# Early expert tiles before both expert stages, and the next attention's first input prepared inside the first

### Which function is being tuned?

```python
def ffn(x, Wg, W1, W2, W3):                    # 4096 tokens of 128, E = 8, H = 352
    scores = x @ Wg.T
    topk_scores, topk_idx = top_k(scores, 2)
    gate = silu(einsum('td,ehd->teh', x, W1)); up = einsum('td,ehd->teh', x, W2)
    y = einsum('teh,edh->ted', gate * up, W3)
    w = einsum('tke,tk->te', one_hot(topk_idx), topk_scores)
    return einsum('te,ted->td', w, y)
x = x + attn_a(layernorm(x), w_q, w_k, w_v1, w_v2)   # x: 8 sequences of 512 tokens, 1 head
x = x + ffn(layernorm(x), Wg, W1, W2, W3)
x = x + attn_b(layernorm(x), Q, K, V, W)             # 16 heads
x = x + ffn(layernorm(x), Wg, W1, W2, W3)            # the same weights as before
```

### Which lines change?

Attention A now routes sequences 0 to 6 only. It plans the 41 tiles of the first six sequences, by the function that attention B uses, ahead of its step NB + 1, and of sequence 6 it sends two groups of eight. The remaining six groups, all of sequence 7 and the plan of the late tiles go into f1, as they stood in f2. In both expert stages this late work is cut into smaller parts at other tiles: ranking is one operation per tile, the plan 14 parts at 14 tiles, the table comes at tile 31 instead of 20, and ScalarE and VectorE issue most of it ahead of their own tile work instead of behind it. Near f1's end, SyncE loads the first sequence's rows, GpSimd sums them, VectorE adds them to `x_tok` and computes the moments, and ScalarE normalises; attention B loses these operations for its first sequence and begins with the transposes. In the diff below, the 14 parts of `last_planned` hold the operations of `late_sizes`, `late_firsts` and `late_facts`; `last_placed` has the two multiplications and the two sums of `route_place`.

```diff
-SENT_THERE = 6
+APPLIED, DOUBLED, TURNED, SCORED, RANKED, COUNTED, PLANNED, TOLD, SENT = 3, 7, 8, 9, 10, 14, 17, 31, 13
+FETCHED = NT - 3
...
-def late_sizes(nc, dve, g, rt, rg):
-def late_firsts(nc, dve, g, rt):
-def late_facts(nc, dve, g, rt):
+def last_ranked(nc, dve, g, rt, rg, b, s):
+    step = s - RANKED
...
+    if step == 0:
+        dve.wait_ge(rg.lo_done, rg.lo["scores", b])
+        nc.vector.tensor_tensor(by4(rt.apart), other, this, ALU.subtract).then_inc(rt.ranking, 1)
+    if step == 1:
...
+    if step == 2:
...
+    if step == 3:
+        dve.wait_ge(rt.ranking, b * 3 + 3)
+        nc.vector.tensor_scalar(rt.taken[:, 0:QT * NE], rt.rank[:], float(NK), None, ALU.is_lt).then_inc(rt.taken_done, 1)
+        nc.vector.tensor_tensor(rt.chosen[:], rt.rank[:].unsqueeze(1).to_broadcast([P, NK, QT * NE]), g.choice[:],
+                                ALU.is_equal).then_inc(rt.placing, 1)
+def last_counted(nc, dve, g, rt, rg, b):
+    ring_filled(dve, rg, key)
...
+    nc.vector.tensor_tensor(rt.base[:, b + 1, :], bank[:, QT * NE:(QT + 1) * NE], rt.base[:, b, :],
+                            ALU.add).then_inc(rg.lo_done, 1)
+def last_placed(nc, dve, g, rt, b, s):
+    if s == COUNTED + 1:
...
+    if s == COUNTED + 2:
...
+def last_planned(nc, dve, g, rt, rg, s):
+    part = s - PLANNED
+    if part == 0:
...
+    if part == 13:
+        dve.wait_ge(step, 25)
+        nc.vector.tensor_tensor(rt.spread[:], g.ident[:].unsqueeze(1).to_broadcast([P, 3, P]),
+                                rt.fact[:].unsqueeze(2).to_broadcast([P, 3, P]), ALU.mult).then_inc(rt.spread_done, 1)
...
-def attention_a(nc, g, pl, ins):
+def attention_a(nc, g, pl, rt, ins):
+    def routed(b):
+        return 0 <= b < NB - 1
...
+        order += [("early", 0)] if s == NB + 1 else []
-    order += [("table", 0)]
...
@@ GpSimd of attention A @@
-                    for j in range(0, 6):
+                    for j in range(0, 6 if s - 3 < NB - 2 else rt.sent):
...
-                if live(s - 3):
+                if 0 <= s - 3 < NB - 2:
                     for j in range(6, NK * QT):
...
@@ TensorE of attention A @@
-            plan_tell(nc, pe, g, rt, rg)
+                if s == NB + 1:
+                    early_tell(nc, pe, g, rt, rg)
...
@@ VectorE of attention A @@
             for s in range(-1, NB + 3):
+                if s == NB + 1:
+                    plan_tiles(nc, dve, g, rt, rg, OLD, g.full_steps)
                 body(s)
-            plan_tiles(nc, dve, g, rt, rg, NB, g.steps)
-            plan_table(nc, dve, g, rg, pl)
+                if s == NB + 1:
+                    early_table(nc, dve, g, rg, pl)
...
@@ experts, SyncE @@
+                if out is None and i == FETCHED:
+                    for k in range(NY):
+                        sp.wait_ge(y_out[k], len(range(k, OLD_DONE, NY)) * 16)
+                    for k in range(NK):
+                        first = g.y_rows[k * CAP:k * CAP + T, :].rearrange("(p t) d -> p t d", p=P)
+                        sp.dma_start(g.yc[k][:], first).then_inc(g.yc_in, 16)
...
@@ experts, VectorE, in the order of one tile @@
+                if rt is not None and s < NT:
+                    last_ranked(nc, dve, g, rt, rg, last_seq, s)
+                    last_placed(nc, dve, g, rt, last_seq, s)
+                    last_planned(nc, dve, g, rt, rg, s)
                 i = s - 1
...
+                if rt is not None and s == SCORED:
+                    route_scored(nc, dve, g, rt, rg, last_seq)
+                if rt is not None and s == COUNTED:
+                    last_counted(nc, dve, g, rt, rg, last_seq)
+                if rt is not None and s == TOLD:
+                    plan_table(nc, dve, g, rg, pl)
                 i = s - 4
...
+                if out is None and s == NT:
+                    rows = g.x_tok[:, 0:QT, :]
+                    dve.wait_ge(g.yc_summed, 1)
+                    nc.vector.tensor_tensor(rows, rows, g.yc[0][:], ALU.add).then_inc(g.yc_added, 1)
+                    moments(nc, dve, g, g.coming, 0, g.yc_added, 1)
+                if out is None and s == NT + 2:
+                    shift(nc, dve, g, g.coming, 0)
...
@@ experts, GpSimd @@
-                for j in range(SENT_THERE, NK * QT):
+                for j in range(rt.sent, NK * QT):
                     route_scatter(nc, pool, g, rt, last_seq - 1, j)
...
+                if out is None and i == NT - 6:
+                    pool.wait_ge(g.yc_in, NK * 16)
+                    nc.gpsimd.tensor_tensor(g.yc[0][:], g.yc[0][:], g.yc[1][:], ALU.add).then_inc(g.yc_summed, 1)
+                if out is None and i == NT - 4:
+                    rstd(nc, pool, g, g.coming, 0)
...
@@ experts, ScalarE, after the tiles @@
+            if out is None:
+                act.wait_ge(g.yc_summed, 1)
+                normalise(nc, act, g, g.coming, 0, lambda t: g.yc[1][:, t, :])

...
@@ build @@
+            rt = Route(nc, half, "a_r", 2, pl, 2)
-            experts(nc, g, "f1", pl)
+            experts(nc, g, "f1", pl, rt=rt)
-            rt = Route(nc, half, "b_r", 1, pl)
+            rt = Route(nc, half, "b_r", 1, pl, 6)
```

More of the change, by code:

```diff
@@ L540, in __init__ @@
         self.buffers = buffers
+        self.sent = sent
         self.rows = [sb(f"rows{i}", [P, NK, QT, ROW], F32) for i in range(buffers)]
@@ L697, in route_place @@
         dve.wait_ge(rt.base_set, 1)
-    elif ("counts", b - 1) in rg.at:
+    else:
         dve.wait_ge(rg.lo_done, rg.lo["counts", b - 1])
@@ L805, in early_table @@
                             ALU.is_gt).then_inc(rg.lo_done, 1)
-def late_sizes(nc, dve, g, rt, rg):
-    per = lambda a: a.unsqueeze(2).to_broadcast([P, NE, CAP // P])
[L812 to L829, removed]
@@ L882, in attention_a @@
-def attention_a(nc, g, pl, ins):
+def last_ranked(nc, dve, g, rt, rg, b, s):
+    step = s - RANKED
+    other = rt.scores[:].rearrange("p (t j) -> p t j", t=QT).unsqueeze(2).to_broadcast([P, QT, NE, NE])
+    this = rt.scores[:].rearrange("p (t e) -> p t e", t=QT).unsqueeze(3).to_broadcast([P, QT, NE, NE])
+    by4 = lambda a: a[:].rearrange("p (t e) j -> p t e j", t=QT)
+    if step == 0:
+        dve.wait_ge(rg.lo_done, rg.lo["scores", b])
+        nc.vector.tensor_tensor(by4(rt.apart), other, this, ALU.subtract).then_inc(rt.ranking, 1)
+    if step == 1:
+        dve.wait_ge(rt.ranking, b * 3 + 1)
+        nc.vector.tensor_tensor(by4(rt.better), by4(rt.apart), g.bar[:].unsqueeze(1).to_broadcast([P, QT, NE, NE]),
+                                ALU.is_ge).then_inc(rt.ranking, 1)
+    if step == 2:
+        dve.wait_ge(rt.ranking, b * 3 + 2)
+        nc.vector.tensor_reduce(rt.rank[:], rt.better[:], AX.X, ALU.add).then_inc(rt.ranking, 1)
+    if step == 3:
[3 more added lines that the diff above has]
+                                ALU.is_equal).then_inc(rt.placing, 1)
@@ new lines, in last_counted @@
+def last_counted(nc, dve, g, rt, rg, b):
+    key = ("counts", b)
+    bank = rg.of(key)
+    ring_filled(dve, rg, key)
+    nc.vector.tensor_tensor(rt.place[:], bank[:, 0:QT * NE].rearrange("p (t e) -> p t e", e=NE),
+                            rt.base[:, b, :].unsqueeze(1).to_broadcast([P, QT, NE]), ALU.add).then_inc(rt.placing, 1)
+    nc.vector.tensor_tensor(rt.base[:, b + 1, :], bank[:, QT * NE:(QT + 1) * NE], rt.base[:, b, :],
+                            ALU.add).then_inc(rg.lo_done, 1)
@@ new lines, in last_placed @@
+def last_placed(nc, dve, g, rt, b, s):
+    rows = rt.rows[b % rt.buffers]
+    if s == COUNTED + 1:
+        dve.wait_ge(rt.placing, b * 5 + 2)
+        nc.vector.tensor_tensor(rt.of_score[:], rt.chosen[:], rt.scores[:].unsqueeze(1).to_broadcast([P, NK, QT * NE]),
+                                ALU.mult).then_inc(rt.placing, 1)
+        nc.vector.tensor_tensor(rt.of_place[:], rt.chosen[:],
+                                rt.place[:].rearrange("p t e -> p (t e)").unsqueeze(1).to_broadcast([P, NK, QT * NE]),
+                                ALU.mult).then_inc(rt.placing, 1)
+    if s == COUNTED + 2:
+        dve.wait_ge(rt.placing, b * 5 + 4)
+        nc.vector.tensor_reduce(rows[:, :, :, GATE], rt.of_score[:].rearrange("p k (t e) -> p k t e", e=NE), AX.X,
+                                ALU.add).then_inc(rt.placing, 1)
+        with nc.allow_low_precision(reason="sums of whole numbers below 2**24"):
+            nc.vector.tensor_reduce(rt.slot[b % rt.buffers][:],
+                                    rt.of_place[:].rearrange("p k (t e) -> p (k t) e", e=NE), AX.X,
+                                    ALU.add).then_inc(rt.slot_done, 1)
@@ new lines, in last_planned @@
+def last_planned(nc, dve, g, rt, rg, s):
+    part = s - PLANNED
+    step = rt.late_step
+    per = lambda a: a.unsqueeze(2).to_broadcast([P, NE, CAP // P])
+    each = lambda a: a[:].unsqueeze(1).to_broadcast([P, 3, NE])
+    kinds = lambda a: a[:].rearrange("p k g e -> p k (g e)")
+    if part == 0:
+        dve.wait_ge(rg.lo_done, rg.lo["counts", NB - 1])
```

(135 more changed lines are left out.)

36 lines of the change are left out of this document (4 added, 32 removed).

### Where does the old version spend its time?

One profiled execution on the slowest core, in us unless ns is written; L12 is line 12 of the kernel. 1 busy time (PEld: TensorE's weight loads), 2 busy tenths in 40 slices (PEclk: granted clock), 3 DMA queues, 4 the chain that ended last, 5 costly groups with the idle time before them and its releaser, 6 DMA issues. The chain is left out here.

```text
span 1331.6 us, 27482 instructions
## 1 busy us (share of the span) xinstructions
PE 1181.1 (89%) x7987; PEld 955.6 (72%) x7987; DVE 922.9 (69%) x2511; ACT 783.4 (59%) x2186; POOL 681.5 (51%) x886
## 2 busy tenths in 40 slices
PE   4998559999389999999999999999999996879993
PEld 3777459999267777777767767777776774769993
DVE  4987648778256676776767767767768664667876
ACT  3555434444167777777776776777766674524441
POOL 2266724444234554664665754755744655235444
PEclk9989579999689999999999999999999999999997
DMA  9981112221087666676776766766755762212234
GB/s 276 378 151 53 41 48 63 59 62 50 21 182 157 145 146 132 149 164 126 152 164 128 156 150 135 155 151 144 154 124 123 155 130 51 59 39 72 62 100 153
DMA packets 110366, 165.12 MB, mean 124 GB/s; under 512 B 40164, under 2 KB 67695, under 8 KB 110224
## 3 DMA queue, kind: packets, MB, share of 16 engines
q1 hardware_dynamic: 97360, 144.34, 47.8%
q0 software_dynamic: 8640, 16.93, 3.8%
q10 hardware_dynamic: 4224, 2.10, 0.5%
HBM read 26.59 MB, written 36.96 MB: 48 GB/s over the span
## 5 line engine op out<-in xcount | busy, mean ns | idle before, releaser
L1726 POOL TENSOR_TENSOR b_probs<-b_probs,b_recip 128x128 f32<-128x128 f32 (+3 forms) x512 | 354.8, 723 | 264.5 <-DVE b_recip L1949 263.8
L490 ACT ACTIVATE b_probs<-b_s_bank,b_neg_max 128x256 f32<-128x256 f32 (+3 forms) x512 | 265.7, 529 | 46.9 <-DVE b_neg_max L482 43.4
L482 DVE TENSOR_REDUCE b_neg_max<-b_s_bank 128x1 f32<-128x256 f32 (+3 forms) x512 | 219.7, 481 | 44.8 <-PE b_s_bank L474 44.5
L1573 POOL DMA_INDIRECT y_rows<-f_y_sb,f_dest x142 | 139.2, 980 | 196.6 <-DVE f_y_sb L1525 186.8
L1781 PE MATMUL b_s_bank<-b_stack 128*128 128x256 f32 (+3 forms) x1024 | 194.1, 332 | 6.9 <-DMA b_stack<-b_qk 4.4
L429 PE MATMUL b_ring<-ident,b_probs 128*128 128x128 f32 x1280 | 174.2, 274 | 5.2 <-ACT b_v L358 2.5
L358 ACT ACTIVATE b_pt<-b_ring 128x512 f32<-128x512 f32 (+1 forms) x192 | 94.3, 525 | 123.3 <-PE b_ring L429 123.3
L429 PEld LDWEIGHTS b_ring<-ident,b_probs 128*128 128x128 f32 x1280 | 144.9, 141 | 30.3 <-issue 6.8
L1483 ACT ACTIVATE f_hid_hi<-f_hid_bank 128x384 fp32r<-128x384 f32 x142 | 69.8, 492 | 164.0 <-PE f_hid_bank L1426 164.0
L1781 PEld LDWEIGHTS b_s_bank<-b_stack 128*128 128x128 f32 x1024 | 146.5, 190 | 25.1 <-issue 12.7
L499 PE MATMUL b_pv_bank<-b_pt,b_v 128*64 128x512 f32 (+3 forms) x1024 | 152.0, 439 | 1.3 <-ACT b_pt L358 1.3
(11 more groups left out here) (345 smaller groups left out, 2643.1 us busy)
## 6 DMA issues: line engine op xcount, KB each, us to landing
b_stack<-b_qk SPq DMA_DIRECT2D x128, 384.0 KB, 3.7
b_stack<-b_qk SPq DMA_DIRECT2D x128, 256.0 KB, 4.5
x_sorted<-a_blank SPq DMA_DIRECT2D x64, 260.0 KB, 5.7
b_stack<-b_qk SPq DMA_DIRECT2D x128, 128.0 KB, 3.9
f_xs<-x_sorted SPq DMA_DIRECT2D x142, 65.0 KB, 1.8
b_yc<-y_rows SPq DMA_DIRECT2D x16, 256.0 KB, 3.6
f_yc<-y_rows SPq DMA_DIRECT2D x16, 256.0 KB, 5.0
y_rows<-f_y_sb,f_dest POOLq DMA_INDIRECT x142
```

Source lines behind the costliest of these rows:

```text
L482: nc.vector.tensor_reduce(sc.neg_max[:, i:i + 1], s_tile(sc, i), AX.X, ALU.max, negate=True).then_inc(sc.max_done, 1)
L490: nc.scalar.activation(probs[:, P_AT[i]:P_AT[i] + (i + 1) * P], s_tile(sc, i), ACT.Exp, bias=sc.neg_max[:, i:i + 1], accum_out=sums[:, i:i ...
L1573: nc.gpsimd.indirect_dma_start(out=g.y_rows, out_offset=bass.IndirectOffsetOnAxis(dest[:, i:i + 1], 0), in_=y_sb[i % NY][:], in_offset=Non ...
L1726: nc.gpsimd.tensor_tensor(part, part, recip[:, i:i + 1].to_broadcast([P, (i + 1) * P]), ALU.mult).then_inc(probs_done, 1)
```

### How fast was the old version?

| | before |
|---|---|
| time, median of 3 runs | 1337.57 us (1334.7 to 1338.54) |
| time of the profiled execution | 1333.68 us |
| its span in the profile | 1331.6 us |
| TensorE busy | 1181.1 us, 89% of the span |
| VectorE busy | 922.9 us, 69% |
| ScalarE busy | 783.4 us, 59% |
| GpSimd busy | 681.5 us, 51% |
| 16 DMA engines | q1 47.8%, q0 (indirect) 3.8% of their span |

### What happened to the run time?

Run time went down by 2.8%.

The changed kernel takes 1298.49 us (median of 3 runs, 1297.31 to 1301.34) against 1337.57 us. The ratio is 0.9717, 95% interval 0.9683 to 0.9751: 38 to 39 us less. Run once more with the experiments it took 1300.23 us, ratio 0.9744 (0.9725 to 0.9763). The profiled execution took 1297.31 us, its span is 1295.5 us, 36.1 us less than before.

The account below looks back on a forecast made before the run. TensorE was taken as the bound, except at three places where it idles or is held up. The terms -15 (A's end) + 10 (f1) - 11 (f2) - 9 (hand-over to B) = -25 us took 1337.6 to about 1313 us, range 1302 to 1327.

Parts of the forecast that it names:

- the three places: Where TensorE idles or is held up: attention A's end, late routing between expert tiles, hand-over to B; together -25 us.
- the price of the late routing: Between expert tiles: half of f2's 21 us remains, so 10 us paid in f1 and 11 us saved in f2.
- the end of attention A: Before f1: without sequence 7's routing, f1 begins near 165.5 instead of 180.3 us, 15 us less.
- the hand-over to attention B: From f1 to B: load, sum, moments and normalising move into f1, saving 9 of 10 us; f1's tail grows a little.
- 5.2 us of hand-over: At attention A's end: from weight splits' end at 160.3 us to f1 near 165.5, after 5.4 us idle before f2.
- VectorE, nearly full in every tile, still does all the work: In f1 and f2: reason given for cutting the late routing to save only about half of its 21 us.
- four uses of the shared bank: In the expert stages: these still interrupt the tiles after cutting, part of why half of 21 us was kept.
- The forecast's rival: Expert stages: cutting saves nothing, 25 us each; 10 us won at A's end; +10, 1347 us; chance of slower 0.06.

### Why was the prediction wrong?

It forecast 1313 us, in a range from 1302 to 1327 us; 1298.5 us were measured. The late routing is the routing of the last sequences and the plan of the late tiles, done between the own tiles of the two expert stages, f1 and f2. The direction and the three places were right, the sum was not: 25 us forecast, 36 in the profile, 39 between the medians. Two steps failed: the price of the late routing, taken as half of the 21 us it was in f2 and measured at a quarter to a third of them, and the end of attention A, where a wait that goes away and a shorter hand-over were not counted. A third, the hand-over to attention B, erred by 3 us the other way and hid part of that. The main cause of the gain is that TensorE starts f1 20.6 us earlier and pays only 5.3 us for it, because the late routing, which cost 21 us in f2 before, now costs 5 to 7 in each. With the late routing as it was put back, in both stages, the changed kernel took 1334.6 us, ratio 0.9991: the earlier start and the earlier first sequence alone gain nothing that can be measured.

Point by point:

- **The end of attention A, forecast 15 us, measured 20.6.** The forecast put the end of the weight splits where it was, at 160.3 us, and added 5.2 us of hand-over. Both were too late. The splits ended at 156.4 us: in the middle of them VectorE had waited 4.37 us for the last sequence's scores (first row below) and ranked that sequence for 1.9 us, which is all gone, while the early plan, put in ahead of them at 135.5 us, took only some 3.5 us. And the hand-over takes 3.3 us (159.68 - 156.37): the 5.4 us of idle time that stood for it were TensorE's at the second expert stage, but VectorE had ended last there (second row, 1128.27 + 0.17), 3.2 us before the first tile. About 0.9 us of the gain lie in the stretch ahead of the change and are scatter: in a second execution of the changed kernel f1 began at 161.85 us. VectorE in the kernel before:

```profile
156.59 0.19 DVE L646 COPY a_r_scores<-a_ring 128x32 f32<-128x32 f32 x1 [4.37 <-PE a_ring L637]
...
1128.27 0.17 DVE L397 TENSOR_SCALAR b_r_m_veps<-b_r_m_mv 128x4 f32<-128x4 f32 x1
```

- **The late routing, forecast at half of 21 us, measured 5.3 us in the first expert stage; the second gained 14.6 us where 11 were forecast.** Over both stages this step was the furthest off, by 8 us. The forecast step "VectorE, nearly full in every tile, still does all the work" failed. VectorE has some 0.4 us per tile in which it waits for `hid_hi`, ScalarE's copy of the tile's transposed hidden rows (row below: 57.6 us over 142 tiles in the kernel before), and parts that fit there cost nothing: tiles with a part of the plan took 2.16 us, as plain ones. The same operations in lumps cost 5.6 and 5.1 us per stage. And the forecast did not price the order of issue at all, though it is the larger part: with all late work on ScalarE and VectorE put behind the tile's own the stages took 11.7 and 12.5 us more, and 10.4 and 8.5 us more with only the four reads of the shared bank moved there. (The shared bank is the one PSUM bank that takes the tiles' transposes and the late routing's matmuls.) The forecast spoke of "four uses of the shared bank", but not of when the bank is read.

```profile
L1531 DVE TENSOR_TENSOR f_hid_lo<-f_hid_bank,f_hid_hi 128x384 fp32r<-128x384 f32 x142 | 79.1, 557 | 57.7 <-ACT f_hid_hi L1483 57.6
```

What is left are four times about 1.5 us, at the four uses of the bank. The Trainium skill, Perfetto Trace Analysis, section Matmuls, asks that independent matmul groups rotate through different PSUM banks, so that the reading of one overlaps the matmuls of the next. This trace agrees: at each of the four uses TensorE waits 0.40 to 0.43 us until VectorE has read the tile's transposes out of the bank. The larger part of the 1.5 us is not the bank's, though: the late routing's own matmuls take 0.66 us for the rows, 1.06 for the scores, 0.28 for the counts and 0.91 for the table. What a bank of its own would save was not tried, as the expert stage already uses eight.
- **The hand-over to attention B, forecast 9 us with the tail, measured 8.9 without it.** The load, sum and normalising left the path as forecast (10 us from load to transpose before), but f1's tail grew by 3.2 us, as TensorE waited 2.20 us for VectorE's moments. So the net term in the profile was 5.7 us, not 9: the forecast let the tail grow by 1 us. With the first sequence prepared in attention B again the kernel took 5.4 us more (3 to 7 by the timing of the changed kernel that it is compared with).
- **The forecast's rival, a slower kernel at 1347 us,** had the late routing at 25 us in each expert stage, with nothing won by cutting it. Cutting and order together brought it to 5 to 7. With the late routing as it was put back, f1 took 28.5 us more than before, 25.4 of them ahead of its tail, which is the rival's price, and f2 1 us more. The time nevertheless stayed at the one of before, by the earlier start (18 us in that run) and the shorter hand-over to B (9 us).

### What carries over to other kernels?

Work moved from a drained hand-over into a busy loop is a loan: its price is set by how it is issued there, and here that price, 20 to 25 or 5 to 7 us per stage, decided between no gain and 2.8%. Issue each part where its engine waits anyway, about as long as that wait at most, and read a shared buffer at once, ahead of anything that waits for the producer's later work. When a hand-over elsewhere is taken as a measure, count from the last engine to finish there, not from the one whose idle time the profile shows.

### What did the runs show of the hardware?

With only the shared bank's readers put behind the tile's own work, the granted clock of TensorE fell inside f1, where the changed kernel's was 1.00 from 166 to 200 us: TensorE was busy for 1.91 of 3.00 us at the bank's first use, and the granted clock was then 0.59 and 0.61, so at its lower level, 1.2 GHz, for most of the next 13 us; the eight small score matmuls took 1.71 us instead of 1.06. Around the same use in f2 of that kernel the clock stayed at 1.00, though TensorE idled for the same 1.11 us. The two tiles behind it took 3.7 us less there than in f1; over the whole stage f2 lost 8.5 us and f1 10.4. The kernel before had such falls, too, in f2: 0.83 from 1160 to 1170 us and 0.91 from 1170 to 1190. So part of what the late routing cost there came through the clock; no run separates that part. Windows of the kernel with the readers behind (us; busy time and count of TensorE, its weight loads, VectorE, ScalarE and GpSimd, then granted clock, DMA share, GB/s), and one of the changed kernel:

```profile
179.00:182.00 3.00, 1.91 (x13) 1.43 (x13) 1.18 (x4) 0.76 (x2) 0.85 (x1) 1.00 0.28 67
182.00:187.00 5.00, 4.68 (x21) 4.60 (x21) 1.32 (x4) 0.97 (x3) 0.97 (x1) 0.59 0.09 26
187.00:195.00 8.00, 6.69 (x35) 6.24 (x35) 3.91 (x12) 2.29 (x6) 1.94 (x2) 0.61 0.07 17
...
1142.00:1156.00 14.00, 10.85 (x77) 9.40 (x76) 7.99 (x23) 4.83 (x14) 3.88 (x4) 1.00 0.15 37
```

```profile
166.00:200.00 34.00, 31.89 (x235) 29.24 (x235) 26.03 (x82) 16.91 (x48) 11.68 (x12) 1.00 0.22 59
```
